# Block convolution with eight products instead of ten in the heads that run beside feed-forward passes

### What is the reference?

```python
kv  = einsum('bhil,bhjl->bijhl', k, k)          # k: (8, 32 heads, 8, 512), from ctx
y   = causal_convolution(kv, ssm_kernel)[..., :512]  # by FFT in the reference
out = y + kv * D[None, None, None, :, None]
out = einsum('bijhl,bhil->bjhl', out, q)        # q from layernorm(x)
x   = x + out                                    # (8, 256, 512)
gate, up = split(layernorm(x) @ w_gate_up.T)     # w_gate_up: (4096, 512)
x   = x + (silu(gate) * up) @ w_down.T           # w_down: (512, 2048)
```

### What does the change do?

Heads 10 to 31 (`few(g)`), that is those whose slot follows a slot with a feed-forward pass, are convolved with eight products. With x[i] the blocks of pair products:

- y0 = T0 x0 is formed in bank 0 and evacuated. T1 x1 is added to it, and the sum is copied by ScalarE to bank 1.
- Bank 0 gets (T1 - T0)(x0 - x1) in addition, which makes y1. Bank 1 gets T2 x2, and is copied back to bank 0 once y1 is out.
- Bank 1 gets (T2 - T0)(x0 - x2), which makes y2. Bank 0 gets (T2 - T1)(x1 - x2), T0 x3 and (T3 - T0) x0, which makes y3.

The signs are carried in the stored differences. The products are placed in four parts of the slot (1, 1, 2 and 4 products) where before there were two (6 and 4). The differences of the Toeplitz rows are formed once on VectorE and written to DRAM; each head loads three difference blocks and one altered block. GpSimd forms three differences of x blocks for each head. The ring of x rows has five steps instead of six; the loads of steps 5, 6 and 7 follow the stores of steps 0, 1 and 2, and the odd steps' stores of the first three tiles move one slot later. For row steps 2 to 7 the normalised rows of the feed-forward input are transposed at the end of the slot that makes them, and not at the beginning of the next. The multiplicand block of `ysb` loses its own four columns for the diagonal and uses a gap in the rest.

```diff
@@ -30,7 +30,8 @@
...
     QW = 2 * HD
-    YW = DIAG * 2 * HD + DIAG
+    YW = DIAG * 2 * HD
     TERMS = HD
...
@@ -40,7 +41,7 @@
...
     WNAT = 4
-    ACC_STEPS = 6
+    ACC_STEPS = 5
     ROW_INC = 16 * BLOCK_BATCHES
...
@@ -59,10 +60,25 @@
...
+    FEW = LAG + 1
+    SHARED = 6
+    y_at = [sum(SHARED if h >= FEW else LB for h in range(g)) for g in range(H + 1)]
...
     KROW = PAD + L + 1
-    kpad_dram = nc.dram_tensor("kpad", (H, KROW), F32)
+    D1, D2, D3 = KROW, KROW + 3 * P, KROW + 5 * P
+    KALL = KROW + 7 * P
+    kpad_dram = nc.dram_tensor("kpad", (H, KALL), F32)
     kpad = kpad_dram.ap()
-    toeplitz = bass.AP(tensor=kpad_dram, offset=0, ap=[[KROW, H], [1, P], [1, L]])
+    def toeplitz(g, at, count):
+        return bass.AP(tensor=kpad_dram, offset=g * KALL + at, ap=[[1, P], [1, count]])
...
@@ -84,7 +100,12 @@
...
+        xdiff = sb("xdiff", [P, 3 * B * PAIRS])
...
+        tdiff = sb("tdiff", [P, 3 * P])
         cT = sb("cT", [P, JB * STEP_HEADS * CW])
...
@@ -100,9 +121,9 @@
...
-        kp = prod[0:H, 0:KROW]
-        k_loaded = prod[0:H, KROW:KROW + L]
-        dcol = prod[0:H, KROW + L:KROW + L + 1]
+        kp = prod[0:H, 0:KALL]
+        k_loaded = a_full[0:H, 0, :]
+        dcol = a_full[0:H, 1, 0:1]
...
@@ -217,7 +242,11 @@
...
             n = post_of(s - 2) if s - 2 < LAG - 1 else None
-            return n if n is not None else post_of(s - 1) if s - 1 >= LAG - 1 else None
+            return n if n is not None else post_of(s - 1) if s == LAG else None
+        def closing(s):
+            return post_of(s) if s >= LAG else None
...
@@ -226,8 +255,16 @@
...
             n = s // STEP_HEADS + 1
-            return n if s % STEP_HEADS == 1 and n < STEPS else None
+            return n if n < STEPS and s % STEP_HEADS == (1 if n < ACC_STEPS else 2) else None
+        def few(g):
+            return g is not None and g >= FEW
+        def toep_count(g):
+            return sum(32 if few(h) else 16 for h in range(g % 2, g + 1, 2))
...
@@ -267,6 +304,8 @@
...
             t_order += [("w",) + gu for gu in prepared(s, 2)]
+            if closing(s) is not None:
+                t_order += [("h", closing(s), bb) for bb in range(BB)]
         t_at = {key: i for i, key in enumerate(t_order)}
...
@@ -303,17 +342,32 @@
...
                         sp.dma_start(batch_of(cnat[:, bb, :], b), batch_rows(ctx, n, bb, b)).then_inc(c_loaded[bb], 16)
+                if n < ACC_STEPS:
+                    load_x(n)
+            def load_x(n):
                 if n >= ACC_STEPS:
                     sp.wait_ge(stored, ROW_INC * BB * (n - ACC_STEPS + 1))
-                wait(sp, x_stats, n * BB)
-                for bb in range(BB):
+                for bb in range(BB):
+                    sp.wait_ge(x_loaded[bb], ROW_INC * n)
                     for b in range(BLOCK_BATCHES):
...
             def load_toep(g):
-                wait(sp, y_ready, (g - 1) * LB)
-                src = toeplitz[g:g + 1, :, :].rearrange("o m x -> (o m) x")
-                sp.dma_start(toep[g % 2][:, :], src).then_inc(toep_loaded[g % 2], 16)
+                if g > 1:
+                    sp.wait_ge(y_ready, y_at[g - 1])
+                t = toep[g % 2]
+                if few(g):
+                    sp.dma_start(t[:, P:L], toeplitz(g, P, L - P)).then_inc(toep_loaded[g % 2], 16)
+                    sp.dma_start(t[:, 0:P], toeplitz(g, D3, P)).then_inc(toep_loaded[g % 2], 16)
+                else:
+                    sp.dma_start(t[:, :], toeplitz(g, 0, L)).then_inc(toep_loaded[g % 2], 16)
+            def load_differences(g):
+                sp.wait_ge(y_ready, y_at[g])
+                sp.dma_start(tdiff[:, 0:2 * P], toeplitz(g, D1, 2 * P)).then_inc(tdiff_loaded, 16)
+                sp.dma_start(tdiff[:, 2 * P:3 * P], toeplitz(g, D2, P)).then_inc(tdiff_loaded, 16)
...
@@ -355,10 +409,12 @@
...
             sp.wait_ge(kp_ready, 2)
-            sp.dma_start(kpad, kp[:, :]).then_inc(kpad_written, 16)
+            sp.dma_start(kpad[:, 0:KROW], kp[:, 0:KROW]).then_inc(kpad_written, 16)
             sp.wait_ge(kpad_written, 16)
...
             load_toep(1)
+            sp.wait_ge(kdiff_ready, 3)
+            sp.dma_start(kpad[:, KROW:KALL], kp[:, KROW:KALL]).then_inc(kdiff_written, 16)
...
@@ -373,13 +429,21 @@
...
                 if s + 2 < H:
+                    if s + 2 == FEW:
+                        sp.wait_ge(kdiff_written, 16)
                     load_toep(s + 2)
...
                         load_natural(w_at[e] + WNAT)
+                if s + 1 < H and few(s + 1):
+                    load_differences(s + 1)
                 for n in range(STEPS):
-                    if end[n] == p - 1:
+                    second = n % TILE_STEPS if end[n] < len(PASSES) - 1 else 0
+                    if end[n] == p - 1 - second:
                         store_step(n)
+                    if end[n] == p - 1 - 2 * second and n + ACC_STEPS < STEPS:
+                        load_x(n + ACC_STEPS)
             sp.wait_ge(stored, ROW_INC * STEPS * BB)
...
@@ -396,7 +460,8 @@
...
                 n, k = divmod(g, STEP_HEADS)
-                wait(pool, y_ready, (g - 1) * LB)
+                if g > 1:
+                    pool.wait_ge(y_ready, y_at[g - 1])
...
@@ -410,6 +475,16 @@
...
+            def differences(g):
+                pool.wait_ge(y_ready, y_at[g])
+                pool.wait_ge(kv_ready, g + 1)
+                w = B * PAIRS
+                x = kv[g % 2]
+                nc.gpsimd.tensor_tensor(xdiff[:, 0:2 * w], x[:, 0:2 * w], x[:, w:3 * w], ALU.subtract)
+                nc.gpsimd.tensor_tensor(xdiff[:, 2 * w:3 * w], x[:, 0:w], x[:, 2 * w:3 * w],
+                                        ALU.subtract).then_inc(xdiff_ready, 1)
...
@@ -432,27 +507,43 @@
...
                     inverse_deviation(h_var, h_rstd, 0, post_of(s - 1) + 1)
-                if context_of(s) is not None:
+                if context_of(s) is not None and averaged(s) is None:
                     inverse_deviation(x_var, x_rstd, BB, context_of(s) + 1)
...
                     split_a(p, 0)
+                if averaged(s) is not None and averaged(s) == context_of(s):
+                    inverse_deviation(x_var, x_rstd, BB, context_of(s) + 1)
                 if post_of(s) is not None and s >= LAG - 1:
                     inverse_deviation(h_var, h_rstd, 0, post_of(s) + 1)
+                if s + 1 < H and few(s + 1):
+                    differences(s + 1)
...
             def evac_y(g, j):
-                act.wait_ge(y_ready, g * LB + j + 1)
+                if few(g):
+                    bank, done = (0, 0, 1, 0)[j], (1, 3, 5, 6)[j]
+                else:
+                    bank, done = j % 2, j + 1
+                act.wait_ge(y_ready, y_at[g] + done)
                 if j == 0:
                     wait(act, multiplied, 3 * (g - 1))
-                y = ps[:, Y_BANK + j % 2, 0:B * PAIRS].rearrange("p (b w) -> p b w", w=PAIRS)
+                y = ps[:, Y_BANK + bank, 0:B * PAIRS].rearrange("p (b w) -> p b w", w=PAIRS)
                 o = ysb[g % 2][:, :].rearrange("p (j b w) -> p j b w", b=B, w=YW)[:, j, :, :]
...
                 nc.scalar.activation(od[:, :, 1:DIAG, HD:QW], yd[:, :, 1:DIAG, :], ACT.Copy)
-                nc.scalar.activation(o[:, :, DIAG * QW:YW], y[:, :, DIAG * HD:PAIRS],
+                nc.scalar.activation(o[:, :, HD:HD + DIAG], y[:, :, DIAG * HD:PAIRS],
                                      ACT.Copy).then_inc(y_evac, 1)
+            def share(g, first):
+                act.wait_ge(y_ready, y_at[g] + (2 if first else 4))
+                act.wait_ge(y_evac, y_at[g] + (0 if first else 3))
+                a, b = (ps[:, Y_BANK + i, 0:B * PAIRS] for i in range(2))
+                nc.scalar.activation(*((b, a) if first else (a, b)), ACT.Copy).then_inc(y_evac, 1)
...
@@ -526,7 +617,9 @@
...
                     round_h(hidden_of(s))
-                if g is not None:
+                if few(g):
+                    evac_y(g, 0)
+                elif g is not None:
                     for j in range(LB if late else LB - 1):
...
@@ -537,15 +630,24 @@
...
                     silu(p, 0)
+                if few(g):
+                    share(g, True)
                 for e in prepared(s, 0):
...
                     keep_down(p - 1)
+                if few(g):
+                    evac_y(g, 1)
                 if p is not None:
                     round_a(p, 0)
+                if few(g):
+                    share(g, False)
                 for e in prepared(s, 1):
                     round_w(*e)
-                if g is not None and not late:
+                if few(g):
+                    evac_y(g, 2)
+                    evac_y(g, 3)
+                elif g is not None and not late:
                     evac_y(g, LB - 1)
...
@@ -555,6 +657,8 @@
...
                     round_w(*e)
+                if closing(s) is not None:
+                    round_h(closing(s))
                 if p is not None:
...
@@ -564,7 +668,7 @@
```

(73 more changed lines are left out.)

### What did one profiled run look like?

One profiled execution on the slowest core, in us unless ns is written; L12 is line 12 of the kernel. 1 busy time (PEld: TensorE's weight loads), 2 busy tenths in 40 slices (PEclk: granted clock), 3 DMA queues, 4 the chain that ended last, 5 costly groups with the idle time before them and its releaser, 6 DMA issues.

```text
span 769.4 us, 9074 instructions
## 1 busy us (share of the span) xinstructions
PE 741.0 (96%) x3392; PEld 601.2 (78%) x3392; DVE 379.5 (49%) x514; ACT 230.8 (30%) x642; POOL 169.1 (22%) x154
## 2 busy tenths in 40 slices
PE   5897999999999999999999999999999999999996
PEld 3675778888888888888888888888888878888884
DVE  2889666565564545546345455545434532222222
ACT  2555434433343232332233222322222111111110
POOL 3423231112220222122122222212221111111110
PEclk9999999999999999999999999999999999999999
DMA  6142664676548854653345642634444446445522
GB/s 187 54 123 64 217 239 158 209 252 218 187 156 258 301 218 151 239 163 127 156 178 178 219 172 74 221 135 178 178 165 164 164 169 210 170 167 217 214 113 55
DMA packets 45499, 134.96 MB, mean 175 GB/s; under 512 B 6480, under 2 KB 14672, under 8 KB 37264
## 3 DMA queue, kind: packets, MB, share of 16 engines
q1 hardware_dynamic: 40368, 108.63, 40.7%
q10 hardware_dynamic: 5088, 25.76, 8.7%
HBM read 104.92 MB, written 29.44 MB: 175 GB/s over the span
## 4 chain that ended last, share of the span: by engine, by line
PE 91%; issue 3%; DVE 2%; ACT 2%; POOL 1%; POOLq 0%; DVEq 0%; ACTq 0%
PE ps L788 45%; PE ps L809 22%; PE ps L770 18%; PE ps L734 5%; POOL kv L408 0%; ACT qT L473 0%; ACT qT L472 0%; ACT ysb L452 0%; DVE prod L577 0%; DVE hT_lo L646 0%; DVE prod L573 0%; DVE oT L595 0%; ACT ysb L453 0%; ACT hT_hi L480 0%; DVE a_full L659 0%
## 5 line engine op out<-in xcount | busy, mean ns | idle before, releaser
L788 PE MATMUL ps<-hT_hi,gu_hi 128*128 128x512 f32 x512 | 209.7, 410 | 3.4 <-DVE hT_lo L646 3.4
L788 PE MATMUL ps<-hT_hi,gu_lo 128*128 128x512 f32 x512 | 199.8, 390 | 0.0
L788 PE MATMUL ps<-hT_lo,gu_hi 128*128 128x512 f32 x512 | 199.4, 389 | 0.0
L421 POOL TENSOR_TENSOR a_lo<-a_full,a_hi 128x512 fp32r<-128x512 f32 x64 | 82.2, 1284 | 514.6 <-ACT a_hi L503 514.6
L770 PE MATMUL ps<-kv,toep 128*128 128x288 f32 x640 | 171.8, 417 | 7.3 <-POOL kv L410 3.4
L770 PEld LDWEIGHTS ps<-kv,toep 128*128 128x128 f32 x640 | 119.7, 193 | 46.4 <-ACT ysb L454 12.6
L659 DVE TENSOR_TENSOR a_full<-ps,a_full 128x512 f32<-128x512 f32 x64 | 44.3, 692 | 196.6 <-PE ps L788 196.6
L668 DVE TENSOR_TENSOR acc<-ps,acc 128x512 f32<-128x512 f32 x128 | 88.2, 689 | 103.0 <-PE ps L809 103.0
L788 PEld LDWEIGHTS ps<-hT_hi,gu_hi 128*128 128x128 f32 x512 | 96.2, 188 | 23.5 <-DVE hT_lo L646 3.8
L788 PEld LDWEIGHTS ps<-hT_hi,gu_lo 128*128 128x128 f32 x512 | 96.1, 188 | 20.9
L788 PEld LDWEIGHTS ps<-hT_lo,gu_hi 128*128 128x128 f32 x512 | 96.3, 188 | 19.9
(11 more groups left out here) (48 smaller groups left out, 486.0 us busy)
## 6 DMA issues: line engine op xcount, KB each, us to landing
gu_hi<-gu_parts SPq DMA_DIRECT2D x24, 1024.0 KB, 7.2
gu_lo<-gu_parts SPq DMA_DIRECT2D x24, 1024.0 KB, 9.3
d_hi<-d_parts SPq DMA_DIRECT2D x24, 512.0 KB, 3.5
d_lo<-d_parts SPq DMA_DIRECT2D x24, 512.0 KB, 4.4
toep<-kpad SPq DMA_DIRECT2D x32, 256.0 KB, 3.5
wnat<-in_L_ffn_w_gate_up SPq DMA_DIRECT2D x32, 256.0 KB, 3.6
gu_parts<-gu_hi ACTq DMA_DIRECT2D x8, 1024.0 KB, 3.9
gu_parts<-gu_lo ACTq DMA_DIRECT2D x8, 1024.0 KB, 6.7
```

What stands on the lines that cost most here:

```text
L421: nc.gpsimd.tensor_tensor(lo, a_full[:, c, 0:columns(p)], hi.bitcast(F32), ALU.subtract).then_inc(a_split, 1)
L788: ins = nc.tensor.matmul(ps[:, UP_BANK if up else GATE_BANK, 0:columns(p)], w_gu[w % 2][a][:, at:at + P], hT_cols(b, steps[0], 0, columns( ...
```

### How long did it take before?

| | before |
|---|---|
| device time, median of 3 | 771.15 us (770.01 to 772.24) |
| profiled execution, its own time | 771.68 us |
| its span in the trace | 769.4 us |
| PE busy | 741.0 us (96%) |
| PEld busy (weight loads, beside PE) | 601.2 us (78%) |
| DVE busy | 379.5 us (49%) |
| ACT busy | 230.8 us (30%) |
| POOL busy | 169.1 us (22%) |
| DMA | 134.96 MB, mean 175 GB/s |

### What did the forecast say?

The prediction took TensorE alone to set the time in the middle of the span. From 771.15 us it took 21.7 for products and 2.5 for earlier transposes, and added 3.0 of costs: 750 us, between 744 and 757.

### What happened to the run time?

New time over old: 0.9714, so faster.

| | before | after |
|---|---|---|
| device time, median | 771.51 us (770.01 to 772.24) | 749.14 us (748.39 to 749.91) |
| profiled execution, its span | 769.4 us | 748.0 us |
| PE busy | 741.0 us | 718.4 us |
| DVE busy | 379.5 us | 409.2 us |
| POOL busy | 169.1 us | 237.1 us |

The ratio is 0.9714, with a 95% interval of 0.9702 to 0.9727: the kernel is 22.4 us faster in the medians, 21.4 us in the spans of the two profiled executions. The granted clock was 0.997 of full speed (2.4 GHz) in both. TensorE's busy time fell by 22.6 us. GpSimd's rose by 68 us, VectorE's by 30 and ScalarE's by 12. TensorE was the limit in both, so that hardly shows in the time.

The account below looks back on a forecast made before the run.

Parts of the forecast that it names:

- the count of products: Convolution on TensorE: two products fewer in each of 22 heads, at 0.49 us each, save 21.7 us.
- The new dependences: ScalarE's share copies between convolution parts: 1 to 2 us of evacuating and copying, against 2.7 us of matmuls before the next part.
- the strongest way to a slower kernel: Every part waits 1 us for a late copy or difference block: 88 us, near 835 us; a third, 776; slower had chance 0.04.
- More breaks in the stream: Two more switches of matmul group in each of 22 slots cost 1 us together.
- The earlier transposes: At beginnings of tiles: transposing a slot sooner removes 2.5 us of the 3.4 us gate and up waited for split rows.
- waits for a bank of a transpose: In the two slots where weights are still prepared: cost put at 1.5 us together with late x rows.
- the smaller ring of x rows: A late x row of the smaller ring may hold up work: within the 1.5 us shared with transpose bank waits.
- The opening: Before the slots: the extra differences and the DRAM write cost 0.5 us.
- The small terms of the forecast: Beside the products: 2.5 us gained by earlier transposes; 1 us for switches, 0.5 for the opening, 1.5 for bank or x-row waits.

### Why was the prediction right, and where its terms were off?

The forecast was 750 us, between 744 and 757; 749.14 us were measured.

**The main cause is the count of products on an engine that never waits there.** The prediction priced a product at 0.49 us (4.93 us for ten) from a slot of the chain of waits and took two products from each of 22 heads, 21.7 us. With nothing but the ten products put back, in the new places, the kernel takes 769.98 us where the changed one takes 749.14: 20.8 us of the 22.4 are the algebra by the medians, and 21.3 of 21.5 when only runs with a mean granted clock of 0.998 to 0.999 are compared. A slot of it takes 21.30 us, and one of the changed kernel 20.36 us. Between 200 and 440 us of the kernel before, TensorE was busy in all 240 us at full granted clock, and there the products left out were worth nearly their whole time, 0.94 us a slot for two of 0.49.

**The new dependences cost nothing because feed-forward matmuls stand between the parts.** The change spreads a head's products over four parts of a slot, and ScalarE must evacuate or copy a bank between them. The prediction held 2.7 us of matmuls against 1 to 2 us of evacuation and copy. In the trace after, ScalarE is done 1.7 to 2.3 us before each part. With the first three of the four parts put together at the beginning of the slot, the kernel takes 792.8 us, 21.5 us more than the kernel before. Against the changed kernel the span grows by 43.2 us, 2.0 us for each head. So the strongest way to a slower kernel was real, and only the places of the parts kept it away. The prediction took the cost in that case as 4 us for each head at worst, or a third of it; the measured 2.0 lie between.

**More breaks in the stream: 1 us was forecast, and none is seen.** The prediction charged two more switches between groups of matmuls in each slot. A slot of ten products in four parts takes 21.30 us, and a slot of the kernel before, where they stood in two, takes 21.31 us.

**The earlier transposes: 2.5 us were forecast from a line of 3.4 us.** This is the step that misread its row. The change transposes the normalised rows at the end of the slot that makes them, so that the next slot's first matmul need not wait for their low part. The 3.4 us were two waits of 1.7 and 1.6, and the one of 1.7 belongs to slot 9, whose transposes the change leaves where they were; 1.6 us went. The cost beside it, waits for a bank of a transpose, was put at 1.5 together with that of the smaller ring of x rows, and is 2.9 us by the waits: 1.46 us at slot 12 and 1.44 at slot 16, where VectorE splits the weights after it has normalised the rows and done the products of the head. Part of it may be GpSimd's new differences, beside which the normalising in these two slots took 2.58 and 2.63 us instead of 0.99 and 1.00; no run took them away, so the share stays open. The ring itself shows no wait of TensorE. So against the kernel before, this part of the change loses 1.3 us in the waits. Yet it is needed with eight products: with it alone undone the kernel takes 753.97 us (752.78 and 752.86 at the changed kernel's clock of 0.997), as the first feed-forward matmul of a tile then waits 2.0 us in two slots for the split of rows, with one product in front of it where there were six. In the kernel before six products covered it.

**The opening: 0.5 us were forecast, none is seen.** At the same granted clock up to there (0.96 between 40 and 80 us in both) the first feed-forward matmul starts at 86.9 us after and at 87.2 before, in spite of the differences of the Toeplitz rows formed and written there.

The terms by the traces: the first gate matmul of the last pass starts at 740.03 us before and at 718.53 after, 21.5 us sooner. Of that 0.3 come from the opening, 1.6 from the row split and 0.6 from a wait for an evacuation in slot 9 that went too, and 2.9 are lost to the bank waits. What is left for the products is 21.5 - 0.3 - 1.6 - 0.6 + 2.9 = 21.9 us, beside the 21.7 forecast. The small terms of the forecast were off by 0.8 to 1.4 us each, and that they cancelled was luck.

### What carries over to other kernels?

Where one engine's chain of work has no holes, price a change by what it takes out of that engine's stream, and put each new dependence behind a stretch of its other work that is longer than the answer takes: here 2.7 us of matmuls over 0.4 to 1.5 us of ScalarE's made it free, and without them it cost more than the saving. Before you count a wait as removed, look up in which slot it stands and whether the change touches that slot. If you take work from the beginning of a stage, ask what it had been covering. If you give work to an idle engine, look also at what it slows beside it.

### What was not expected of the hardware?

A plain fp32 product of 288 columns that stands alone between fp32r matmuls took 0.49 us, as in a run of four (1.94 us): switching form within the stream cost nothing that the chain shows. Between two waits the same product took 0.77 us.

VectorE's instructions became longer while GpSimd formed differences: a product with q of 1.23 us took up to 2.12, and a normalising pair of 1.00 took 2.6. GpSimd's slowed as well: the difference of 288 columns took 0.99 us at its shortest and 1.79 in the median. This makes nearly all of VectorE's 30 us. Even so, the 98 us that GpSimd and VectorE were busy longer, and DMA traffic up from 134.96 to 139.41 MB, left TensorE's pace as it was, at 2.72 to 2.77 us for twelve matmuls of 512 columns.
